# Dense attention, VectorE's order: two subtractions put at other places of their slots

**Profile.** How to read it: one execution, slowest core, us unless ns; L and a number is a source line. 1 busy time by engine, 2 the same in 40 slices (tenths; PEclk the granted TensorE clock), 3 DMA queues, 4 the chain that set the end, 5 groups by cost and what they waited for, 6 DMA issues and landing times. The chain is left out here.

```text
span 1881.9 us, 41627 instructions
## 1 busy us (share of the span) xinstructions
PE 1711.4 (91%) x14679; PEld 1308.2 (70%) x14679; DVE 1413.4 (75%) x3752; ACT 1098.0 (58%) x2774; POOL 1099.5 (58%) x1718
## 2 busy tenths in 40 slices
PE   4899999999999999999999999978999997189988
PEld 3678787878777788877877887755555554139974
DVE  7898786888977878878788788766567764775746
ACT  6577776667777667767666676643133332174534
POOL 5578595686776957868668578410366663181210
PEclk9899999999999999999999999997999999596998
DMA  3210111011010000100000000436299895400100
GB/s 124 74 51 30 60 35 53 19 36 46 18 38 31 24 19 18 63 26 19 20 31 23 24 1 24 140 109 227 71 279 269 272 268 173 144 19 23 45 7 26
DMA packets 74649, 140.24 MB, mean 75 GB/s; under 512 B 10921, under 2 KB 44818, under 8 KB 74194
## 3 DMA queue, kind: packets, MB, share of 16 engines
q1 hardware_dynamic: 63634, 105.37, 18.3%
q0 software_dynamic: 9984, 30.42, 4.8%
q10 hardware_dynamic: 832, 1.84, 0.3%
HBM read 111.73 MB, written 25.86 MB: 73 GB/s over the span
## 5 line engine op out<-in xcount | busy, mean ns | idle before, releaser
L920 DVE TENSOR_TENSOR att_pT<-att_pT 128x512 bf16<-128x512 f32 (+1 forms) x512 | 321.1, 651 | 175.6 <-ACT att_pT L729 173.0
L565 PE MATMUL att_out<-att_V,att_pT 128*128 128x128 bf16 x5760 | 388.2, 220 | 13.6 <-DVE att_pT L920 11.8
L565 PEld LDWEIGHTS att_out<-att_V,att_pT 128*128 128x128 bf16 x5760 | 350.3, 98 | 40.5 <-DVE att_pT L920 24.0
L729 ACT ACTIVATE att_pT<-att_pT 128x512 bf16<-128x512 f32 (+1 forms) x512 | 277.9, 571 | 131.9 <-PE att_pT L551 131.9
L735 ACT ACTIVATE att_prob<-att_scores,att_negmax 128x512 f32<-128x512 f32 (+1 forms) x512 | 330.2, 654 | 19.5 <-DVE att_negmax L909 19.5
L542 PE MATMUL att_scores<-att_K,att_Q 128*128 128x512 bf16 (+1 forms) x1536 | 324.9, 361 | 0.1
L907 DVE TENSOR_REDUCE att_mx<-att_scores 128x1 f32<-128x512 f32 (+1 forms) x512 | 291.4, 631 | 1.3 <-PE att_scores L542 1.2
L551 PE MATMUL att_pT<-att_ident,att_prob 128*128 128x128 f32 x1920 | 275.9, 275 | 0.0
L542 PEld LDWEIGHTS att_scores<-att_K,att_Q 128*128 128x128 bf16 x1536 | 151.1, 98 | 145.1 <-issue 3.5
L551 PEld LDWEIGHTS att_pT<-att_ident,att_prob 128*128 128x128 f32 x1920 | 210.1, 141 | 0.9
L465 PE MATMUL att_aux<-att_wkv,att_kvT 128*128 128x256 bf16 x1350 | 168.2, 274 | 22.7 <-DVE att_aT L881 14.8
(11 more groups left out here) (342 smaller groups left out, 3230.2 us busy)
## 6 DMA issues: line engine op xcount, KB each, us to landing
moe_wa<-in_wa_l SPq DMA_DIRECT2D x80, 480.0 KB
att_wq<-wq_s SPq DMA_DIRECT2D x12, 512.0 KB, 3.7
att_wo<-wo_s SPq DMA_DIRECT2D x12, 512.0 KB, 3.8
moe_y<-y_s SPq DMA_DIRECT2D x8, 768.0 KB, 4.5
att_stage<-in_ctx_l SPq DMA_DIRECT2D x9, 512.0 KB, 4.2
near_s<-att_windows POOLq DMA_DIRECT2D x8, 576.0 KB, 5.6
win_near<-near_s SPq DMA_DIRECT2D x32, 144.0 KB
moe_wb<-in_wb_l SPq DMA_DIRECT2D x80, 48.0 KB
```

The costliest lines, as they stand in the source:

```text
L565: last = nc.tensor.matmul(out_ps[:, i % 2, :], pT[:, i % 2, a, k, :], V[:, par, k, w, :], start=(k, a, w) == (0, 0, 0), stop=(k, a) == (KT ...
L729: nc.scalar.activation(pT[:, i % 2, 0, 4 * j:4 * j + m, :], pT_ps[j % 2][:, 0:m, :], ACT.Copy).then_inc(s["pt_hi"], 1)
L920: nc.vector.tensor_tensor(pT[:, i % 2, 1, 4 * j:4 * j + m, :], pT_ps[j % 2][:, 0:m, :], pT[:, i % 2, 0, 4 * j:4 * j + m, :], ALU.subtract) ...
```

**Starting point.**

| quantity | value |
|---|---|
| time, median of 3 runs | 1883.34 us (1881.84 to 1884.39) |
| time of the profiled execution | 1883.7 us |
| span of the profiled execution | 1881.9 us |
| TensorE matmul busy | 1711.4 us (91%) |
| VectorE busy | 1413.4 us (75%) |
| ScalarE busy | 1098.0 us (58%) |
| GpSimd busy | 1099.5 us (58%) |
| mean granted TensorE clock | 0.952 of full speed |

**Reference program.**

```python
q = (draft_hidden @ Wq.T).reshape(bsz, draft_len, H, HD)
q = _rms_norm(q, q_norm_w).transpose(0, 2, 1, 3)
kv_in = jnp.concatenate([context_hidden, draft_hidden], axis=1)
k = (kv_in @ Wk.T).reshape(bsz, total_len, KVH, HD)
v = (kv_in @ Wv.T).reshape(bsz, total_len, KVH, HD).transpose(0, 2, 1, 3)
k = _rms_norm(k, k_norm_w).transpose(0, 2, 1, 3)
...
q = _rope(q, draft_position_ids)
k = _rope(k, full_position_ids)
k = jnp.repeat(k, N_REP, axis=1)
v = jnp.repeat(v, N_REP, axis=1)
scores = jnp.einsum('bhqd,bhkd->bhqk', q, k) * SCALE
probs = jax.nn.softmax(scores, axis=-1)
attn = jnp.einsum('bhqk,bhkd->bhqd', probs, v)
attn = attn.transpose(0, 2, 1, 3).reshape(bsz, draft_len, H * HD)
return attn @ Wo.T
```

**Modification.** Two things change in VectorE's order, and in nothing else. `tokens_low` moves from the end of slot 0 to directly behind the row maxima of that slot (three times in the run). The work at a slot's end is put in a function `extra`; in slot 6 it is called before the slot's `amid` and `behind` tasks instead of after them. In slot 6 the only such work is `split_low` (seven times), and the tasks are the addition of an output product to x (`("WO", 0)`) and the low half of the queries (`("QT", 1)`).

```diff
+                def extra(i, g):
+
+                    b, at = g // KVH, (g % KVH, i)
+                    if b + 1 < B:
+                        if at == STATS_AT:
+                            token_stats(b + 1)
+                        if at == NORMALISE_AT:
+                            normalise(b + 1)
+                        for k in TRIG_AT.get(at, ()):
+                            trig_step(b + 1, k)
+                    if (g, i) in SPLIT_AT:
+                        split_low(SPLIT_AT[g, i])
+                    if at == SUMS_AT:
+                        nc.vector.reduce_sum(msum[:, :], csum[:, b % 2, :, :], AX.X).then_inc(s["sums_ready"], 1)
+
                 def slot(i, g, u, first, prep, last):
 ...
                     if not last:
                         row_max(tile, i)
+                        if (g % KVH, i) == TURN_AT and g // KVH + 1 < B:
+                            tokens_low(g // KVH + 1)
                     for x_ in ahead:
                         task(*x_, g, u)
 ...
                     for kind, n in projected(i, prep):
                         raw_rows(kind, n, g + 1, 1 - u)
+                    if i == 6 and not last:
+                        extra(i, g)
                     for x_ in amid + behind:
                         task(*x_, g, u)
                     if last:
                         return
-                    b, at = g // KVH, (g % KVH, i)
-                    if b + 1 < B:
-                        if at == STATS_AT:
-                            token_stats(b + 1)
-                        if at == NORMALISE_AT:
-                            normalise(b + 1)
-                        if at == TURN_AT:
-                            tokens_low(b + 1)
-                        for k in TRIG_AT.get(at, ()):
-                            trig_step(b + 1, k)
-                    if (g, i) in SPLIT_AT:
-                        split_low(SPLIT_AT[g, i])
-                    if at == SUMS_AT:
-                        nc.vector.reduce_sum(msum[:, :], csum[:, b % 2, :, :], AX.X).then_inc(s["sums_ready"], 1)
+                    if i != 6:
+                        extra(i, g)
```

**Effect.** The kernel needs nearly the same time, 0.28% less.

With both moves the kernel takes 1878.78 us (median of 10 runs, 1877.3 to 1880.44) against 1883.96 us before (10 runs, 1881.84 to 1885.9). The ratio is 0.9972 with a 95% interval of 0.9964 to 0.9981: 5.2 us faster.

What follows compares the result with a forecast made beforehand. TensorE was taken to bound the dense attention, losing time where VectorE has yet to release the shared bank. The sum was 1883.3 - 6.3 + 1 = 1878.0 us, likeliest 1878.2 us, range 1874.0 to 1882.5 us.

Steps and rivals of the forecast that it cites:

- the gain from moving the turned tokens: Slot 0, three times: TensorE's waits for the low half of the turned tokens, 6.3 us, nearly all come back.
- the loss from moving the splits: Wait moves from slot 7 to slot 6: 7 us lost against 6.0 us gone, about 1 us lost.
- seven new waits in slot 6: Slot 6: splits before the addition stall TensorE, five large x 1.2 us, two small x 0.5 us, 7 us.
- as many old ones gone in slot 7: Slot 7: TensorE's seven waits for the low half of the keys, 6.0 us, disappear.
- the slower outcome that the forecast named: New slot 6 stalls and slot 7 waits all stay, half of tokens' gain given back: about 1887.5 us; slower chance 0.07.

**Why the prediction came out near the time, and where it was wrong.**

The forecast was 1878.2 us and the time is 1878.78 us, but that they are so near is luck. Two terms of the sum were too small by about the same amount, with opposite signs: the gain from moving the turned tokens was put at 6.3 us and measured 9.7 us, the loss from moving the splits was put at 1 us and measured 4.3 to 4.9 us.

**The tokens' move.** The forecast was 6.3 us of TensorE's waits given back. With this move alone the waits for the turned tokens went from 6.3 to 0.6 us, and at one clock (with the time that stretches at the lower clock cost taken off) the attention was 5.8 us shorter. The mechanism and that size were right, and the work that VectorE put off held nothing up: TensorE's waits for the low halves of the probabilities were 7.7 us before and are 7.5 us with this move. Measured in whole time, though, the move gave 9.7 us (1883.59 to 1873.85 us). Most of the rest is TensorE's clock, a term that the forecast did not have. The kernel before spends three stretches of the attention at the lower level in both of its traces, this one two and one, and each costs 1.7 us (5 us at a mean granted clock of 0.66). On average that is 2.6 us less. The timed runs show somewhat more: over the whole kernel 93.1 us of full speed were not granted before and 88.4 us with this move (means of 13 and 5 runs), 4.7 us less, good to about 1 us. Why an earlier subtraction leaves TensorE more often at the upper level stays open.

**The splits' move.** This is the step that failed. The forecast had seven new waits in slot 6 (7 us) and as many old ones gone in slot 7 (6.0 us), and so 1 us lost. Made alone, the move cost 4.3 us; on top of the other it cost 4.9 us (1873.85 to 1878.78 us). Two things were misread.

First, all seven waits for the low half of the keys in slot 7 were put down to the split before them. Three of them, in groups 2, 6 and 10, are set by something else in the main. Slot 7 of group 6, kernel before (timeline):

```profile
582.96 1.00 ACT L784 ACTIVATE att_tab<-att_tab 128x960 f32<-128x960 f32 x1
583.87 1.08 ACT L785 ACTIVATE att_tab<-att_tab,att_halfpi 128x960 f32<-128x960 f32 x1
584.86 0.57 ACT L703 ACTIVATE att_K<-att_aux 128x512 bf16<-128x512 f32 x1
...
585.47 0.69 DVE L881 TENSOR_TENSOR att_K<-att_aux,att_K 128x512 bf16<-128x512 f32 x1 [0.20 <-ACT att_K L703]
...
586.22 0.55 PE L482 MATMUL att_aux<-att_ident,att_kp 128*128 128x128 f32 x3 [0.65 <-DVE att_K L881]
```

The same slot with both moves:

```profile
577.89 1.28 ACT L784 ACT_TABLE_LOAD   x1
...
579.18 1.00 ACT L784 ACTIVATE att_tab<-att_tab 128x960 f32<-128x960 f32 x1
...
580.09 1.08 ACT L785 ACTIVATE att_tab<-att_tab,att_halfpi 128x960 f32<-128x960 f32 x1
...
581.08 0.57 ACT L703 ACTIVATE att_K<-att_aux 128x512 bf16<-128x512 f32 x1
...
581.69 0.69 DVE L881 TENSOR_TENSOR att_K<-att_aux,att_K 128x512 bf16<-128x512 f32 x1 [0.75 <-ACT att_K L703]
...
582.43 0.55 PE L482 MATMUL att_aux<-att_ident,att_kp 128*128 128x128 f32 x3 [0.65 <-DVE att_K L881]
```

There ScalarE loads a table and computes the next batch's sines and cosines, and only then writes the high half of the keys. VectorE waits for ScalarE in both kernels, 0.20 us before and 0.75 us with both moves, and TensorE waits 0.65 us in both. The list of waits names the engine that came last, VectorE; the one that set the time was a step further back. So these three waits were 2.2 us before and 2.0 us stayed, while the new waits came in full in those groups as well. The Trainium skill (ScalarE: Activation LUTs, What ACT_TABLE_LOAD costs) puts the table load at about 1283 ns; the trace agrees with 1.28 us.

Second, the new waits were priced at 7 us and came to 8.2 us: 1.5 us instead of 1.2 for four of the splits. Ahead of the addition the large split takes 1.47 us instead of 1.22, and the GpSimd product that runs beside it takes 1.43 us where its neighbour of the same form takes 0.50. At the slot's end, and behind the addition, the split takes 1.21 to 1.22 us. A product beside it does not by itself lengthen the split: behind the addition a product of the same form starts 0.02 us after the split and takes 1.51 us, and the split takes 1.21. All five splits of 1.47 to 1.48 us started about 0.1 us into a GpSimd product of 0.50 us that was already running. The Trainium skill (VectorE: DVE Perf Modes, Two Vector instructions with no wait between them) says that a VectorE instruction with two SBUF tensor inputs, which the split is, reads one of them through an interface that it shares with GpSimd. The lengthened instructions agree with that, but no run here took GpSimd's work away, so this cause is argued only. New waits less waits gone is then 8.2 - 4.0 = 4.2 us, which is what the traces at one clock show.

That the cost comes from standing ahead of the addition was shown outright: with the splits between the addition and the low half of the queries the kernel took 1873.96 us, 4.8 us less than with them ahead of it.

Part of the slower outcome that the forecast named did come: all the new waits stayed, and so did three of the old ones. Its other part, half of the tokens' gain given back, did not. (By its own terms that outcome adds up to about 1887.2 us, not 1887.5.)

**The main cause of the measured 5.2 us.** The tokens' move is the gain (9.7 us alone), the splits' move takes 4.9 us of it back, because TensorE's transposes of the queries then wait 8.2 us for an addition that stands behind the splits, and only 4.0 us of other waits go.

How the 5.2 us divide between waits and clock is known only roughly. In the traces the attention is 6.1 us shorter with both moves: 1.0 us of it at one clock, and 5.1 us are three stretches at the lower clock, which the kernel before has in both traces and this one in neither. But that is the attention, and part of it is lost elsewhere. The attention is taken here up to a mark near its end, the start of the next to last addition to x. Behind this mark the kernel before takes 639.2 and 639.0 us and the kernel with both moves 641.8 and 639.4 us. Over the whole span (span times one less the mean granted clock) the traces have 90.5 and 92.2 us of full speed not granted before, 92.9 and 87.0 us with both moves, so 1.3 us less on average. The timed runs have 93.1 us before (13 runs) and 90.3 us with both moves (10 runs), 2.8 us less, and 2.0 us less of work and waits at full speed, each good to about 1 us. So some 1 to 3 of the 5.2 us are clock and the rest is waits and work; TensorE's visible waits for the turned tokens, the keys and the addition fell only from 12.3 to 11.2 us.

The kernel with the splits' move alone shows why the attention by itself misleads. Its trace has no stretch at the lower clock either, and it comes to the mark at 1241.42 us, earlier than in both traces of the kernel before (1242.66 and 1241.97 us). Yet this kernel takes 1887.87 us against 1883.59 us (medians), and 1886.21 us in the traced run: behind the mark that trace needs 643.0 us, 3.9 us more than before, for which no cause was found.

**What to carry to other kernels.**

Before work is moved into an engine's idle time, look at what ended that idle time, and whether the work would stand ahead of something that this very wait depends on: the 1.38 us of VectorE's idle time hung on transposes that the addition releases, so a split ahead of the addition moved the idle time and did not fill it. A repeated wait in a list is a sum over places; look at one with the suspected cause and one without before pricing all of them alike. And judge moves one by one, because a sum that fits the measured time can hide two terms that are both wrong: here a gain of 9.7 us and a loss of 4.9 us passed for 6.3 and 1. The tokens' move alone was the better change, 4.9 us faster than both.

**What the hardware showed that was not expected.**

TensorE's clock fell at the same three places in two traces of one kernel, taken apart from one another (213 to 218, 285 to 290 and 889 to 894 us, 0.66 each), and with two VectorE subtractions reordered it fell in none of them, again in two traces. In front of the first TensorE had waited 2.42 us; the other two came in slot 7 of groups 2 and 10, right behind three waits, in its first trace of 0.65 to 0.94, 0.31 and 0.84 to 1.13 us. The same slots with both moves have waits of 0.65, 0.30 and 1.13 us and stay at 1.00, so the waits just in front do not decide it by themselves. The first place shows the same even more plainly. With the splits' move alone TensorE waited longer there, 2.74 us, and the projections behind the wait took 1.48 us instead of 2.48:

```profile
214.28 2.48 PE L465 MATMUL att_aux<-att_wkv,att_kvT 128*128 128x256 bf16 x12 [2.42 <-DVE att_kvT L937]
```

The same place with the splits' move alone, and the granted clock there:

```profile
214.87 1.48 PE L465 MATMUL att_aux<-att_wkv,att_kvT 128*128 128x256 bf16 x12 [2.74 <-DVE att_kvT L937]
214.00:219.00 5.00, 4.13 (x48) 3.88 (x49) 2.51 (x4) 2.19 (x8) 1.79 (x3) 1.00 0.31 109
```

The Trainium skill (TensorE: Matmul & The Clock Gate, What's actually happening) says that the clock has two levels and that how busy TensorE has lately been picks between them; the traces agree on the two levels (inside the first stretch, from 215 to 218 us, the granted clock is 0.50, and at the same place with both moves 1.00), and what tips it in one order and not in the other stays open.
